# Soft mixture of slots, first pass: bias folded into the product, logits taken from PSUM by ScalarE and VectorE

**Profile.** One profiled execution on the slowest core, in us unless ns is written; L12 is line 12 of the kernel. 1 busy time (PEld: TensorE's weight loads), 2 busy tenths in 40 slices (PEclk: granted clock), 3 DMA queues, 4 the chain that ended last, 5 costly groups with the idle time before them and its releaser, 6 DMA issues. The chain is left out here.

```text
span 5277.1 us, 93126 instructions
## 1 busy us (share of the span) xinstructions
PE 3736.1 (71%) x28693; PEld 2709.0 (51%) x28693; DVE 3147.3 (60%) x6307; ACT 2414.3 (46%) x9512; POOL 2221.7 (42%) x2767
## 2 busy tenths in 40 slices
PE   7979677677789799946895127553999857296274
PEld 5646344445467577734564015553777623164264
DVE  6847598788856465667786504223666559686111
ACT  6959322233334577732395102221777622295142
POOL 3443488566644222223552361332332236452522
PEclk8979899788889899977897558776999979597587
DMA  5024100100000000000005012444000023200265
GB/s 77 2 40 54 25 0 0 40 0 0 0 11 2 21 4 4 3 2 4 9 12 87 26 42 69 134 131 131 0 0 0 0 80 101 39 2 1 74 192 171
DMA packets 365135, 209.88 MB, mean 40 GB/s; under 512 B 216195, under 2 KB 337308, under 8 KB 363524
## 3 DMA queue, kind: packets, MB, share of 16 engines
q1 hardware_dynamic: 351252, 180.60, 14.0%
q0 software_dynamic: 13568, 25.41, 1.5%
HBM read 156.33 MB, written 54.30 MB: 40 GB/s over the span
## 5 line engine op out<-in xcount | busy, mean ns | idle before, releaser
L1919 POOL TENSOR_TENSOR l1x_Sx<-l1x_Sx,l1x_sm 128x512 f32<-128x512 f32 x128 | 133.8, 1046 | 377.7 <-DVE l1x_sm L2062 377.7
L2836 POOL DMA_INDIRECT l2f_results<-l2f_b_ys,l2f_b_xb x160 | 155.4, 971 | 325.2 <-DVE l2f_b_ys L2824 265.0
L1919 POOL TENSOR_TENSOR l3a_Sx<-l3a_Sx,l3a_sm 128x512 f32<-128x512 f32 x128 | 133.8, 1045 | 353.6 <-DVE l3a_sm L2062 353.6
L2819 DVE TENSOR_TENSOR l2f_b_h<-l2f_b_sg,l2f_b_G 128x128 f32<-128x128 f32 x160 | 46.0, 288 | 299.2 <-ACT l2f_b_sg L2800 273.5
L2121 ACT ACTIVATE l1x_Sx<-l1x_Sx,l1x_nmx 128x128 f32<-128x128 f32 x512 | 200.1, 402 | 13.2 <-DVE l1x_nmx L2056 13.2
L2121 ACT ACTIVATE l3a_Sx<-l3a_Sx,l3a_nmx 128x128 f32<-128x128 f32 x512 | 199.3, 394 | 14.6 <-DVE l3a_nmx L2056 14.4
L1060 PE MATMUL l0f_acc<-l0f_d_xk,l0f_d_Z 128*128 128x128 f32 x1024 | 145.6, 286 | 79.8 <-POOL l0f_d_Z L1018 79.5
L1014 POOL TENSOR_TENSOR l0f_c_Z<-l0f_c_Z,l0f_c_mx 128x512 f32<-128x512 f32 x128 | 159.2, 1275 | 99.0 <-DVE l0f_c_mx L1119 99.0
L1060 PEld LDWEIGHTS l0f_acc<-l0f_d_xk,l0f_d_Z 128*128 128x128 f32 x1024 | 125.0, 192 | 146.3 <-POOL l0f_d_Z L1018 141.3
L1052 PE MATMUL l0f_c_L<-l0f_phiT,l0f_c_xnT 128*128 128x512 f32 x256 | 178.6, 833 | 29.6 <-DVE l0f_c_Z L1112 29.0
L1181 ACT ACTIVATE l0f_d_Z<-l0f_d_Z 128x512 f32<-128x512 f32 x128 | 80.6, 630 | 240.1 <-POOL l0f_d_Z L1014 240.1
(11 more groups left out here) (709 smaller groups left out, 12968.2 us busy)
## 6 DMA issues: line engine op xcount, KB each, us to landing
l3f_b_W<-in_l3f_we SPq DMA_DIRECT2D x72, 514.0 KB
l2f_b_W<-in_l2f_w SPq DMA_DIRECT2D x160, 192.0 KB
l3x_Mb<-l3x_dram_max SPq DMA_DIRECT2D x32, 512.0 KB, 3.3
l2f_sorted<-l2f_blank SPq DMA_DIRECT2D x1, 10400.0 KB, 61.3
l2f_b_xb<-l2f_sorted SPq DMA_DIRECT2D x40, 260.0 KB, 2.9
l2f_o_y<-l2f_results SPq DMA_DIRECT2D x8, 1024.0 KB, 5.9
l3f_sorted<-l3f_blank SPq DMA_DIRECT2D x1, 4680.0 KB
l3f_b_xb<-l3f_sorted SPq DMA_DIRECT2D x18, 260.0 KB, 2.8
```

The lines of the kernel that those rows point to most:

```text
L1919: pool.tensor_tensor(quad(Sx, s, q), quad(Sx, s, q), bcast_in(sm[:, s, 4 * q:4 * q + 4], P), ALU.mult).then_inc(w_done, 1)
L2836: pool.indirect_dma_start(Ys[:, :], bass.IndirectOffsetOnAxis(slot(j)[:, P:P + 1].bitcast(I32), 0), ys[:, j % 4, :], None, bounds_check=NB ...
```

**Timings so far.**

| | before |
|---|---|
| time, median of 3 (lowest to highest) | 5287.68 us (5285.09 to 5288.38) |
| profiled execution: time, span | 5278.88 us, 5277.1 us |
| mean granted TensorE clock | 0.847 |
| PE, DVE, ACT, POOL busy over the span | 71%, 60%, 46%, 42% |
| first pass, 600 to 935 us: PE, DVE, ACT, POOL busy | 253.95, 298.33, 91.22, 282.01 of 335 us |
| granted clock in that stretch | 0.99 |

**Reference program.**

```python
def _L0_ffn_ref(x, phi_w, phi_b, expert_w, expert_b):
    logits = (jnp.einsum('tzd,ed->tze', x, phi_w) + phi_b).reshape(t, z, n, p)
    D = jax.nn.softmax(logits, axis=3)
    C = jax.nn.softmax(logits, axis=2)
    X_tilde = jnp.einsum('tznp,tzd->npd', D, x)
    ...
x = x + _L0_ffn_ref(_layernorm(x, axis=-1), L0_ffn_phi_w, L0_ffn_phi_b, L0_ffn_expert_w, L0_ffn_expert_b)
```

**Patch.** The first pass gets a function of its own, `dispatch_slots`, written out for all 32 blocks without a loop. The bias is no longer added: the normed features of a token sum to zero, so `fold_bias` subtracts the last row of the weights from all rows and puts the bias in the place of the last row, and the transposed tokens (`XT`, one tile for all blocks, filled with ones by GpSimd ahead) keep ones in their last row. ScalarE copies quarters 1 to 3 of the logits from PSUM to `Z`; for quarter 0 VectorE takes the maxima and subtracts them straight from PSUM, so GpSimd subtracts in three quarters. GpSimd's rstd for the block after next moves behind the subtraction of quarter 1. Logits have three banks instead of two. `fold_bias` is a block of its own ahead of the loads of the stage, which stay, since the second pass uses them.

```diff
--- before.py
+++ after.py
@@ -1208,6 +1208,188 @@
         sems.clear()
 
 
+def dispatch_slots(nc, C, sems, tag, X, XT, phiX, acc, zero):
+    with ExitStack() as x:
+        sb = lambda n, shape: x.enter_context(nc.sbuf_tensor(f"{tag}_{n}", shape, F32))
+        ps = lambda n: x.enter_context(nc.psum_tensor(f"{tag}_{n}", [P, 512], F32))
+        ln = LayerNorm(nc, sb)
+        xk = sb("xk", [P, 2, DM])
+        Z = sb("Z", [P, 2, SLOTS])
+        mx = sb("mx", [P, 2, 4, 16])
+        sm = sb("sm", [P, 2, 4, 16])
+        T = ps("T")
+        banks = [ps("L0"), ps("L1"), ps("L2")]
+        L = [banks[0], banks[1], banks[2], banks[1]]
+        (xnt_mm, xnt_done, keep_done, l_mm, ev_done, first_max, max_done, first_sub, sub_done, exp_done, part_sum,
+         inv_done, w_done, tail_mm) = sems(14)
+        ln.sems(sems)
+        def quarter(b, q):
+            return Z[:, b % 2, q * 512:(q + 1) * 512]
+        def by_expert(t):
+            return t.rearrange("p (e m) -> p e m", m=PER)
+        with nc.Block() as block:
+            @block.gpsimd
+            def _(pool):
+                def subtract(b, q):
+                    wait(pool, max_done, 3 * b + q)
+                    part = by_expert(quarter(b, q))
+                    pool.tensor_tensor(part, part, bcast_in(mx[:, b % 2, q, :], PER), ALU.subtract).then_inc(sub_done, 1)
+                def normalise(b, q):
+                    wait(pool, inv_done, 4 * b + q + 1)
+                    part = by_expert(quarter(b, q))
+                    pool.tensor_tensor(part, part, bcast_in(sm[:, b % 2, q, :], PER), ALU.mult).then_inc(w_done, 1)
+                ln.rstd(pool, 0, 0, C)
+                ln.rstd(pool, 1, 1, C)
+                for b in range(NB + 1):
+                    for q in range(4):
+                        if b > 0:
+                            normalise(b - 1, q)
+                        if b < NB and q > 0:
+                            subtract(b, q)
+                        if q == 1 and b + 2 < NB:
+                            ln.rstd(pool, b + 2, b % 2, C)
+            @block.tensor
+            def _(pe):
+                def normed_T(b):
+                    wait(pe, xnt_done, b)
+                    wait(pe, ln.done, b + 1)
+                    nc.tensor.transpose(T[:, 0:P], ln.xn[:, b % 2, :], C.ident).then_inc(xnt_mm, 1)
+                def logits(b, q):
+                    wait(pe, xnt_done, b + 1)
+                    if q == 0:
+                        wait(pe, first_sub, b)
+                    else:
+                        wait(pe, ev_done, 3 * b + (0, 0, -1, 1)[q])
+                    nc.tensor.matmul(L[q][:, :], tile_of(XT, b), phiX[:, q * 512:(q + 1) * 512],
+                                     start=True, stop=True).then_inc(l_mm, 1)
+                def dispatch(b, q):
+                    wait(pe, w_done, 4 * b + q + 1)
+                    wait(pe, keep_done, b + 1)
+                    for k in range(4):
+                        mm = nc.tensor.matmul(acc[q][:, k * P:(k + 1) * P], quarter(b, q)[:, k * P:(k + 1) * P],
+                                              xk[:, b % 2, :], start=False, stop=False, skip_group_check=True)
+                    mm.then_inc(tail_mm, 1)
+                for k in range(4):
+                    nc.tensor.matmul(acc[k][:, :], zero[:, 0:P], zero[:, :], start=True, stop=False,
+                                     skip_group_check=True)
+                normed_T(0)
+                for b in range(NB + 1):
+                    for q in range(4):
+                        if b < NB:
+                            logits(b, q)
+                        if q == 1 and b + 1 < NB:
+                            normed_T(b + 1)
+                        if b > 0 and q > 0:
+                            dispatch(b - 1, q - 1)
+                    if b > 0:
+                        dispatch(b - 1, 3)
+            @block.vector
+            def _(dve):
+                def first_quarter(b):
+                    wait(dve, l_mm, 4 * b + 1)
+                    nc.vector.tensor_reduce(mx[:, b % 2, 0, :], by_expert(L[0][:, :]), AXX, ALU.max).then_inc(first_max, 1)
+                    wait(dve, first_max, b + 1)
+                    wait(dve, tail_mm, 4 * b - 7)
+                    nc.vector.tensor_tensor(by_expert(quarter(b, 0)), by_expert(L[0][:, :]),
+                                            bcast_in(mx[:, b % 2, 0, :], PER), ALU.subtract).then_inc(first_sub, 1)
+                def maxima(b, q):
+                    wait(dve, ev_done, 3 * b + q)
+                    nc.vector.tensor_reduce(mx[:, b % 2, q, :], by_expert(quarter(b, q)), AXX,
+                                            ALU.max).then_inc(max_done, 1)
+                def sums(b, q):
+                    wait(dve, exp_done, 4 * b + q + 1)
+                    nc.vector.tensor_reduce(sm[:, b % 2, q, :], by_expert(quarter(b, q)), AXX, ALU.add).then_inc(part_sum, 1)
+                    wait(dve, part_sum, 4 * b + q + 1)
+                    nc.vector.reciprocal(sm[:, b % 2, q, :], sm[:, b % 2, q, :]).then_inc(inv_done, 1)
+                def scale(b):
+                    wait(dve, keep_done, b - 1)
+                    ln.scale(nc, dve, b, b % 2, X, xnt_mm)
+                for b in range(2):
+                    ln.moments_of(nc, dve, b, b, X)
+                    scale(b)
+                for b in range(NB + 1):
+                    if b + 2 < NB:
+                        ln.moments_of(nc, dve, b + 2, b % 2, X)
+                    for q in range(4):
+                        if b > 0:
+                            sums(b - 1, q)
+                        if b < NB:
+                            if q == 0:
+                                first_quarter(b)
+                            else:
+                                maxima(b, q)
+                    if b + 2 < NB:
+                        scale(b + 2)
+            @block.scalar
+            def _(act):
+                def copy_normed(b):
+                    wait(act, xnt_mm, b + 1)
+                    nc.scalar.copy(tile_of(XT, b)[0:P - 1, :], T[0:P - 1, 0:P]).then_inc(xnt_done, 1)
+                def keep(b):
+                    wait(act, tail_mm, 4 * b - 4)
+                    nc.scalar.copy(xk[:, b % 2, :], ln.xn[:, b % 2, :]).then_inc(keep_done, 1)
+                def evict(b, q):
+                    wait(act, tail_mm, 4 * b - 7 + q)
+                    wait(act, l_mm, 4 * b + q + 1)
+                    nc.scalar.copy(quarter(b, q), L[q][:, :]).then_inc(ev_done, 1)
+                def exps(b, q):
+                    if q == 0:
+                        wait(act, first_sub, b + 1)
+                    else:
+                        wait(act, sub_done, 3 * b + q)
+                    nc.scalar.activation(quarter(b, q), quarter(b, q), ACT.Exp).then_inc(exp_done, 1)
+                copy_normed(0)
+                for b in range(NB):
+                    evict(b, 1)
+                    exps(b, 0)
+                    evict(b, 2)
+                    if b + 1 < NB:
+                        copy_normed(b + 1)
+                    exps(b, 1)
+                    evict(b, 3)
+                    keep(b)
+                    exps(b, 2)
+                    exps(b, 3)
+        sems.clear()
+def fold_bias(nc, sems, d, phiX, last):
+    phi_in, row_in, minus_done = sems(3)
+    with nc.Block() as block:
+        @block.sync
+        def _(sp):
+            sp.dma_start(phiX[:, :], d["l0f_phiT"]).then_inc(phi_in, 16)
+            sp.dma_start(last[:, :], d["l0f_phiT"][P - 1:P].to_broadcast([P, SLOTS])).then_inc(phi_in, 16)
+            sp.wait_ge(minus_done, 1)
+            sp.dma_start(phiX[P - 1:P, :], d["l0f_phi_b"].rearrange("(a n) -> a n", a=1)).then_inc(row_in, 16)
+            sp.wait_ge(row_in, 16)
+        @block.vector
+        def _(dve):
+            dve.wait_ge(phi_in, 32)
+            nc.vector.tensor_tensor(phiX[:, :], phiX[:, :], last[:, :], ALU.subtract).then_inc(minus_done, 1)
+    sems.clear()
 def stage_l0_ffn(nc, C, sems, d, X):
 
 
@@ -1215,12 +1397,16 @@
         sb = lambda n, shape: x.enter_context(nc.sbuf_tensor(f"l0f_{n}", shape, F32))
         phiT = sb("phiT", [P, SLOTS])
         phi_b = sb("phi_b", [P, SLOTS])
-        zero = sb("zero", [P, 512])
         val = sb("val", [P, 16, DM])
         with ExitStack() as y:
             sy = lambda n, shape: y.enter_context(nc.sbuf_tensor(f"l0f_{n}", shape, F32))
             ps = lambda n: y.enter_context(nc.psum_tensor(f"l0f_{n}", [P, 512], F32))
+            XT = sy("XT", [P, NB * DM])
+            phiX = sy("phiX", [P, SLOTS])
+            last = sy("last", [P, SLOTS])
+            zero = sy("zero", [P, 512])
             acc = [ps(f"acc{k}") for k in range(4)]
+            fold_bias(nc, sems, d, phiX, last)
             w_in, z_done = sems(2)
             with nc.Block() as block:
                 @block.sync
@@ -1232,8 +1418,12 @@
                 @block.vector
                 def _(dve):
```

(5 more changed lines are left out.)

**Estimate beforehand.** Where the change acts, a ring through four engines was taken as the bound, not VectorE's total work. The added block's +13 us less 4.5 us saved in the pass gave +8.5 us, so 5296.5 us, range 5288 to 5305.

**Effect.** The edit hardly moved the run time (+0.3%).

The changed kernel takes 5296.7 us (median of 23 runs, 5286.08 to 5313.23), the kernel before, run beside it, 5281.26 us (24 runs). The ratio is 1.003 with a 95% interval of 1.0024 to 1.0037: slower by 12.7 to 19.5 us. The two profiled executions whose spans follow differ by 23.6 us, more than the medians: one trace of each kernel shows where a stage changed, not what the whole change is worth.

What follows compares the result with a forecast made beforehand.

Steps and rivals of the forecast that it cites:

- Slower by over 0.2%: Whole kernel: the change makes it slower by more than 0.2%; chance 0.38.
- within 0.2%: Whole kernel: its time stays within 0.2% of the kernel before; chance 0.54.
- a block paid in full: In front of the stage: the added weight preparation overlaps with nothing and costs +13 us.
- a ring that hardly gains: First pass: a cycle through four engines sets the pace; about 0.1 us saved in each of 30 blocks, 3 us.
- two loads of 1 MB each again: Added block: two loads as the stage already has, 8.1 us from issue to the next work.
- 2.3 us of subtraction: Added block: a subtraction of 2048 columns, reckoned as four of the 0.63 us pieces, 2.3 us.
- the one-row load: Added block: estimated at 2.5 us, since small loads land after 1.8 to 4.0 us.
- its last normalisation: First pass, each block: GpSimd gets there at 7.2 us against 7.30 before, with 3.16 us more to the next block.
- the two ends: First pass, start and close outside the 30 blocks: about 1.5 us saved.
- The rival: First pass: GpSimd's freed slot shortens every block by 1.05 us, 34 us over 32 blocks, kernel about 5267 us; faster 0.08.

**Why the prediction was right.**

The kernel was forecast at 5296.5 us in a range of 5288 to 5305 and took 5296.7 us. That the two agree to 0.2 us is luck: the kernel before, which the forecast took at 5288 us, measured 5281.26 us when run beside the changed one, and the true step is +15.4 us, where +8.5 was forecast. "Slower by over 0.2%" came out, to which 0.38 was given against 0.54 for "within 0.2%". The direction and both mechanisms (a block paid in full, a ring that hardly gains) held; the sum of the step was too small by almost half.

**The main cause of the loss is the block that folds the bias into the weights.** It stands in front of the stage and overlaps with nothing. In the trace the stretch from the stage's first load to its first work grows from 8.1 to 20.5 us, +12.3 us. With only this block added to the old kernel, the time was 5298.34 us, ratio 1.0035 (1.0022 to 1.0047): no less than the whole loss. With the new first pass and without the block (the bias left out of that pass) it was 5280.3 us, ratio 1.0001 (0.999 to 1.0012), and the changed kernel beside it took 5293.56 us: 13.3 us go with the block. The forecast put 13 us on it: 8.1 us for two loads of 1 MB each again (measured 7.2), 2.3 us of subtraction (measured 2.29; the working given, four pieces of 0.63 us, would be 2.5), 2.5 us for the one-row load (2.57 us from its issue to the next issue). The Trainium skill, "DMA: Bandwidth & Descriptors", section "Anatomy of one DMA", gives about 2.0 us of fixed cost to a transfer of any size, measured there on the path that GpSimd issues through; the 2.57 us for 8 KB here, a wait and a barrier included, are in line with it, on the path of the sync engine.

**The new pass hardly gained, and the reason given was right.** The change took three additions of 645 ns a block from VectorE and one subtraction of 1.05 us from GpSimd. The forecast said the pass runs on a ring of VectorE's first maximum, GpSimd's middle steps, TensorE's last product and the next block's first logits, and put a block at 10.3 to 10.4 us; it takes 10.33 against 10.46 before, and the pass 340.7 against 345.3 us, 4.6 us where 4.5 was forecast. The terms fit too: GpSimd starts 2.37 us into the block (2.4 forecast), reaches its last normalisation at 7.17 us (7.2 forecast), and 3.16 us later the next block begins, as before. On this ring GpSimd lost its first subtraction, but started later, at the reciprocal of quarter 1 (2.37 us after the block's start instead of 1.49), and got the small rstd pair (0.79 us) between its steps as before. That the ring and no engine's total work is the limit was shown by moving this pair alone to where GpSimd idled 2.47 us: the block fell to 9.56 us, the pass from 341.2 to 317.4 us, the kernel by 19.9 us to 5273.62 us, under the kernel before (0.999, 0.9982 to 0.9999).

The near hit on the pass hides one term. The forecast gave 3 us to 30 blocks and 1.5 us to the two ends; from the first block's first maximum to the last block's the pass lost 3.0 us, and 1.6 us outside. But 30 blocks at the measured 0.13 us are 3.9 us, the closing block gave 0.4 us more, and one block in the middle took 1.3 us longer, while TensorE's granted clock was 0.50. That did not happen in the middle of the old pass (three traces), nor of the new one with the pair moved. No run shows why it does.

**What the forecast left out.** It had no term behind the first pass. The second pass, whose code is not touched, takes 523.8, 523.2 and 523.8 us in the three traces with the old first pass and 526.2, 526.3, 525.8 and 526.2 in four with the new one: +2.4 us. It goes with the new first pass and not with the block, since the old pass behind the block has 523.2. With the small tile of zeros declared at its old place, and so the later tiles at their old addresses, the second pass took 524.5 us, but its blocks kept the new pace (457.7 us from the first to the last, 457.6 to 458.0 with the new first pass, 455.4 to 456.0 with the old). So addresses are not shown as the cause, which stays open.

That makes 12.3 - 4.6 + 2.4 = 10.1 us by the traces, where the medians say 15.4 us (12.7 to 19.5) and, in a repeat, 14.5 us (8.4 to 17.4). Some 4 to 5 us are not located; the repeat's interval allows for none. They may lie behind the stage: from layer 1 to the end the five traces with the block take 3789.1 to 3798.6 us and the three without it 3782.5 to 3794.7. But the unchanged kernel's own two traces differ by 12 us there, so this is not shown. Nor is it excluded that the block costs more than its own 12.3 us: added alone to the old kernel, it cost 19.3 us by the medians, 11.6 to 24.8 by the interval.

**The rival did not come.** It would have needed GpSimd's freed microsecond to shorten each block, 34 us in all. The freed time became idle time: GpSimd waits 2.52 us a block in the new pass (63.1 us over 25 blocks, all before its normalisations), against 1.54 us before (24.6 and 14.0 us over 25).

**What to carry to other kernels.**

Before counting what a change takes from an engine, follow one period of the steady state through all engines and add only what stands on that ring; here 51 us less VectorE work and 26 us less GpSimd work in 260 us gave 1.3% of the pass, while moving 0.79 us of work into a gap, with none removed, gave close to 7%. A preparation step in front of a stage that nothing overlaps is paid transfer by transfer (12.3 us here), so it must be compared with the gain of the whole loop (4.6 us here), or be placed where something else runs. And judge a forecast by its step: here the total agreed to 0.2 us while the step was 6.9 us off.

**What the runs showed of the hardware.**

VectorE's subtraction over 2048 columns of f32 took 2293 ns, the very number that the Trainium skill, "GPSIMD Engine Reference", section "Elementwise — side-by-side cycle accounting", gives for an addition of that size on VectorE; over 512 columns with PSUM as a source it took 691 ns. GpSimd's operations with two inputs of 512 columns took 1047 ns in the first pass, where the small operand is repeated along the inner axis, and 1275 ns in the second, where it is repeated along the outer one. TensorE's granted clock fell from 1.00 to 0.50 once, for about 3 us, in the steady part of the new first pass in four traces (the changed kernel's two, the one without the block, and the one with the zeros moved back): one block took 11.6 us there instead of 10.34. The time from the first normalisation of the cross attention ahead to the stage's first load was 307.7 us in one trace of the unchanged kernel and 301.7 us in the other: steps of 6 us come and go in code that nobody touched.
